# Blank rows for all expert slots written ahead of time from SBUF, in place of counted tails from a DRAM tile

## The edit

`slot_in` is filled with blank rows over its whole length (800 tiles of 128 rows in 80 copies of ten tiles, and the 15 spare tiles in four copies) from `blank_row`, an SBUF tile [128, 4, 258], by ScalarE's queue, two copies after each chunk's edge lists and zero fill. One copy of ten tiles is 10 x 128 x 1,032 bytes = 1.32 MB; all of them are 105.7 MB, the spare tiles 2.0 MB. GpSimd waits for all copies before its first scatter into `slot_in`. The DRAM tensor `blank` and its three writes, the addresses of the tails (a matmul, an operation of VectorE, a semaphore) and the sixteen tail copies (eight on each of two queues) are gone. The source of the zero fills is the first 256 columns of `blank_row` in place of an own tile of 896 columns, so the fills of windows 0 and 1 have runs of 224 numbers where they had 896.

```diff
--- before.py
+++ after.py
@@ -34,7 +34,6 @@
 LEAD = 4
 ZAHEAD = 6
 ZS = 6
-ZEROS = 7 * P
 assert COLS * P >= NE and SUB * TWIN <= 1024
 
 
@@ -139,8 +138,11 @@
 NSLOT = X * CAP + SPARE * P
 ROW = D + 2
 XR = 8
-FILLS = X + SPARE
-MROWS = 2 * NP + FILLS * P
+SETS = 4
+MROWS = 2 * NP + SETS * P
+BLANK = 10
+BLANKS = [(t, BLANK, (t * P // CAP) % SETS, 0) for t in range(0, X * CAP // P, BLANK)] + [(X * CAP // P, SPARE, 0, 1)]
+assert CAP // P % BLANK == 0
 assert STEPS <= P
 
 FG = 6
@@ -211,7 +213,6 @@
         ends0 = dram("ends0", (3, END0), I32)
         ends1 = dram("ends1", (3, END1), I32)
         slot_in = dram("slot_in", (NSLOT, ROW))
-        blank = dram("blank", (FILLS * P, ROW))
         moe_out = dram("moe_out", (MROWS, D))
 
         RING = SLOTS * PIECE * P
@@ -298,13 +299,13 @@
         step_cmp = used[:, P + 2 * X:P + 3 * X]
         step_cum = used[:, P + 3 * X:P + 4 * X]
         step_row = used[0:1, 2 * P:4 * P].bitcast(I32)
-        fill_row = used[0:1, 4 * P + 2 * D:4 * P + 2 * D + X].bitcast(I32)
         gamma_sb = used[:, 4 * P:4 * P + D]
         beta_sb = used[:, 4 * P + D:4 * P + 2 * D]
         idx_tmp = sb("idx_tmp", [P, 3, FIRST], I32)
         spare_at = sb("spare_at", [P, 2, FIRST], I32)
 
-        zeros = sb("zeros", [P, ZEROS])
+        blank_row = sb("blank_row", [P, SETS, ROW])
+        zeros = blank_row[:, 0, 0:D]
         ident = sb("ident", [P, P])
         below = sb("below", [P, P])
         ones = sb("ones", [P, P])
@@ -334,9 +335,9 @@
         pos_f = sb("pos_f", [P, 4])
         pos_t = [sb(f"pos_t{b}", [P, 4], I32) for b in range(2)]
         ids = sb("ids", [P, W, 2], I32)
-        fill_ids = sb("fill_ids", [P, FILLS], I32)
         step_f = sb("step_f", [P, 4])
         done = sb("done", [P, 1])
+        trash = sb("trash", [P, SETS], I32)
 
         s_src = sb("s_src", [P, 1], I32)
         s_dst = sb("s_dst", [P, 1], I32)
@@ -411,11 +412,9 @@
         counted = sem("counted")
         tiles_ready = sem("tiles_ready")
         cumulated = sem("cumulated")
-        tails_known = sem("tails_known")
         steps_found = sem("steps_found")
         steps_turned = sem("steps_turned")
         steps_ready = sem("steps_ready")
-        blank_out = sem("blank_out")
         slots_blank = sem("slots_blank")
         w2_in = sem("w2_in")
         xs_in = sems("xs_in", XR)
@@ -470,19 +469,21 @@
                     target = e[:, k, 0:n].bitcast(F32) if k == 2 else e[:, k, 0:n]
                     eng.dma_start(target, view).then_inc(ext_in[c % 3], 16)
 
-        def fill_window(eng, w, run=224):
+        def fill_window(eng, w):
+
+            run = 224
             wait(eng, zeroed[w % ZS], 16 * (w // ZS))
             eng.dma_start(adj_w[w, :, 0:W * P].rearrange("p (a b) -> p a b", b=run),
                           over(zeros[:, :], 0, [[0, W * P // run], [1, run]])).then_inc(zeroed[w % ZS], 16)
 
-        def blank_spare(eng):
-
-            eng.dma_start(slot_in[X * CAP:NSLOT, :], blank[X * P:FILLS * P, :]).then_inc(slots_blank, 16)
-
-        def blank_tail(eng, e):
-
-            at = eng.value_load(fill_row[0:1, e:e + 1], min_val=e * CAP, max_val=e * CAP + CAP - P)
-            eng.dma_start(slot_in[bass.ds(at, P), :], blank[e * P:(e + 1) * P, :]).then_inc(slots_blank, 16)
+        def blank_slots(eng, k):
+
+            t, n, b, step = BLANKS[k]
+            if step:
+                for m in range(0, n, SETS):
+                    eng.dma_start(rows_of(slot_in, t + m, min(SETS, n - m)), blank_row[:, 0:min(SETS, n - m), :]).then_inc(slots_blank, 16)
+            else:
+                eng.dma_start(rows_of(slot_in, t, n), over(blank_row[:, b, :], 0, [[0, n], [1, ROW]])).then_inc(slots_blank, 16)
 
         def piece_of(v, s0, s1):
             return adj_w[v, :, s0 * P:s1 * P]
@@ -531,11 +532,6 @@
             sp.wait_ge(x_in[LGS - 1], 32)
             for w in range(2, ZAHEAD):
                 fill_window(sp, w)
-            sp.dma_start(blank[:, 0:D].rearrange("(e p) d -> p e d", p=P), zeros[:, 0:D].unsqueeze(1).to_broadcast([P, FILLS, D])).then_inc(blank_out, 16)
-            with nc.allow_non_contiguous_dma("one number per row"):
-                sp.dma_start(blank[:, D:D + 1].rearrange("(e p) d -> p e d", p=P), fill_ids[:, :].bitcast(F32).unsqueeze(2)).then_inc(blank_out, 16)
-                sp.dma_start(blank[:, D + 1:ROW].rearrange("(e p) d -> p e d", p=P), zeros[:, 0:FILLS].unsqueeze(2)).then_inc(blank_out, 16)
-
 
             sp.wait_ge(slow_known, 1)
             slow = sp.value_load(slow_i[0:1, 0:1], min_val=0, max_val=1)
@@ -590,11 +586,8 @@
 
 
             sp.wait_ge(a_used, take())
-            sp.wait_ge(tails_known, 1)
-            for e in range(X // 2):
-                blank_tail(sp, e)
             sp.wait_ge(steps_ready, 1)
-            sp.wait_ge(slots_blank, 16 * (X + 1))
+            sp.wait_ge(slots_blank, 16 * (X * CAP // P // BLANK + -(-SPARE // SETS)))
             for b in range(3):
                 sp.wait_ge(tok_scattered[b], 16 * sum(2 * tok_shape(i)[1] for i in range(b, PAIRS, 3)))
             for s in range(STEPS):
@@ -633,7 +626,7 @@
             pool.iota(row_id[:], [[0, 1]], base=0, channel_multiplier=1, allow_small_or_imprecise_dtypes=exact).then_inc(iotas, 1)
             pool.iota(slot_base[:], [[CAP, X]], base=0, channel_multiplier=0, allow_small_or_imprecise_dtypes=exact).then_inc(iotas, 1)
             pool.iota(ids[:], [[P, W], [NP, 2]], base=0, channel_multiplier=1, allow_small_or_imprecise_dtypes=exact).then_inc(iotas, 1)
-            pool.iota(fill_ids[:], [[P, FILLS]], base=2 * NP, channel_multiplier=1, allow_small_or_imprecise_dtypes=exact).then_inc(iotas, 1)
+            pool.iota(trash[:], [[P, SETS]], base=2 * NP, channel_multiplier=1, allow_small_or_imprecise_dtypes=exact).then_inc(iotas, 1)
 
             pool.wait_ge(slow_known, 1)
             slow = pool.value_load(slow_i[0:1, 0:1], min_val=0, max_val=1)
@@ -663,6 +656,7 @@
                         pool.indirect_dma_start(adj[:, :], bass.IndirectOffsetOnAxis(ap=idx_all[:, col:col + 1], axis=0),
                                                 tot_all[:, col:col + 1], None).then_inc(put[c % 4], 16)
 
+            pool.wait_ge(slots_blank, 16 * (X * CAP // P // BLANK + -(-SPARE // SETS)))
             for i in range(PAIRS):
                 b = i % 3
                 pool.wait_ge(tok_placed, i + 1)
@@ -689,7 +683,7 @@
                 act.dma_start(base_row[:, :], bass.AP(dst.tensor, dst.offset + FIRST * P, [[NE, 1], [LC * P, W - 1]])).then_inc(dst_in, 16)
             act.wait_ge(fills, 2)
             for w in range(2):
-                fill_window(act, w, ZEROS)
+                fill_window(act, w)
             act.wait_ge(fills, 3)
             for w in range(2):
                 act.wait_ge(zeroed[w], 16)
@@ -745,18 +739,20 @@
                     if c == W - 1:
                         act.wait_ge(ends1_copied, 64)
                     load_ext(act, c)
-                act.wait_ge(blank_out, 48)
-                blank_spare(act)
+                act.wait_ge(consts_ready, 1)
+                for k in range(len(BLANKS)):
+                    blank_slots(act, k)
             with act.Else():
+                act.wait_ge(consts_ready, 1)
+                per_chunk = -(-len(BLANKS) // (W - LEAD - 4))
                 for c in range(LEAD + 1, W):
                     if c == W - 1:
                         act.wait_ge(ends1_copied, 64)
                     load_ext(act, c)
                     if c + 1 < W:
                         fill_window(act, c + 1)
-                    if c == LEAD + 8:
-                        act.wait_ge(blank_out, 48)
-                        blank_spare(act)
+                    for k in range(per_chunk * (c - LEAD - 1), min(per_chunk * (c - LEAD), len(BLANKS))):
+                        blank_slots(act, k)
 
 
             def tok_root(i):
@@ -810,9 +806,6 @@
                                           bias=b1_sb[:, bass.ds(e * FH + c, 1)])
                 last.then_inc(h_kept, 1)
 
-            act.wait_ge(tails_known, 1)
-            for e in range(X // 2, X):
-                blank_tail(act, e)
             act.wait_ge(steps_ready, 1)
             for s in range(4):
                 load_w1(act, s, expert_of(act, s))
@@ -845,7 +838,7 @@
             dve.memset(dst_all[96:CK, CL:CL + CHALO], PAD_DST)
             dve.drain()
             dve.memset(done[:], 0.0).then_inc(fills, 1)
-            dve.memset(zeros[:], 0.0).then_inc(fills, 1)
+            dve.memset(blank_row[:, 0, :], 0.0).then_inc(fills, 1)
             dve.memset(G[:, W - 1, :], 0.0).then_inc(fills, 1)
             dve.memset(ones[:], 1.0)
             dve.memset(bad[:], 0.0)
@@ -854,6 +847,9 @@
             dve.tensor_scalar(tri_eye[:, X:2 * X], diff_id[0:X, 0:X], 0.0, None, ALU.is_equal)
             dve.tensor_scalar(tri_eye[:, 0:X], diff_id[0:X, 0:X], 0.0, None, ALU.is_le)
             dve.tensor_scalar(below[:], diff_id, 0.0, None, ALU.is_lt)
```

(7 more changed lines are left out.)

## What the kernel has to compute

```python
h = layernorm(x)                                   # x: (6250, 256)
for k in range(2):                                 # two hops
    h = segment_sum(edge_val[:, None] * h[edge_src], edge_dst)   # 206,250 edges
    output = output + h @ W[k]
x = x + output + bias
t = layernorm(x)
topk_vals, topk_idx = top_k(t @ gate_w + gate_b, 2)              # 16 experts
moe = sum over the two: softmax(topk_vals) * (relu(t @ w1[e] + b1[e]) @ w2[e] + b2[e])
x = x + layernorm(t + moe) * gamma + beta
```

## The kernel as it stood

| | before |
|---|---|
| time, median of 3 | 3071.77 us (3069.9 to 3073.55) |
| profiled execution | 3072.89 us, span 3071.1 us |
| TensorE matmul busy | 2759.3 us (90%) |
| GpSimd busy | 1772.9 us (58%), of it 1555.5 us in 1,612 scatters into `adj` |
| VectorE / ScalarE busy | 1292.7 us (42%) / 363.2 us (12%) |
| DMA | 571.69 MB, mean 186 GB/s; SyncE's queue 366.61 MB, ScalarE's 174.10 MB, GpSimd's 28.66 MB |
| zero fills on ScalarE's queue | 45 of 3,136 KB, median 15.2 us from issue to landing |
| chain that ended last | PE 83%, issue 8%, DVE 4%, all else 1% or less each |

### Its profile

One profiled execution on the slowest core, in us unless ns is written; L12 is line 12 of the kernel. 1 busy time (PEld: TensorE's weight loads), 2 busy tenths in 40 slices (PEclk: granted clock), 3 DMA queues, 4 the chain that ended last, 5 costly groups with the idle time before them and its releaser, 6 DMA issues.

```text
span 3071.1 us, 36074 instructions
## 1 busy us (share of the span) xinstructions
PE 2759.3 (90%) x11084; PEld 1930.7 (63%) x11084; DVE 1292.7 (42%) x3118; ACT 363.2 (12%) x950; POOL 1772.9 (58%) x1835
## 2 busy tenths in 40 slices
PE   3997777788999999999999999999799977999986
PEld 1475555556656665566555555444588867999974
DVE  7566434444455545343444433200244332433338
ACT  2600000000000000000000000000244332333320
POOL 4777777777777777777777777770032231322220
PEclk9998888899999999999999999999899988999997
DMA  9797555565665665656655563221655538888865
GB/s 277 149 319 233 200 190 176 165 191 167 200 201 181 193 211 173 199 170 197 186 173 173 163 185 97 85 83 49 216 165 164 171 112 243 249 243 252 248 202 193
DMA packets 495648, 571.69 MB, mean 186 GB/s; under 512 B 92312, under 2 KB 402789, under 8 KB 495170
## 3 DMA queue, kind: packets, MB, share of 16 engines
q1 hardware_dynamic: 242408, 366.61, 39.0%
q10 hardware_dynamic: 190954, 174.10, 18.6%
q0 software_dynamic: 62096, 28.66, 3.7%
HBM read 372.78 MB, written 200.57 MB: 187 GB/s over the span
## 4 chain that ended last, share of the span: by engine, by line
PE 83%; issue 8%; DVE 4%; DMA 1%; DVEq 1%; POOL 1%; ACT 1%; SPq 1%; ACTq 0%; POOLq 0%
PE row L1281 34%; PE row L1284 17%; PE col L1294 9%; PE row L1384 7%; PE col L1393 6%; PE col L1307 6%; PE row L1244 2%; PE eq L1375 1%; POOL slot_in L673 1%; DVE room L1222 0%; DVEq L1214 0%; DVE room L1025 0%; DVE stats L1195 0%; PE row L1336 0%; DMA room<-moe_out 0%
## 5 line engine op out<-in xcount | busy, mean ns | idle before, releaser
L663 POOL DMA_INDIRECT adj<-tot_all,idx_all x1612 | 1555.5, 965 | 519.4 <-issue 490.9
L1281 PE MATMUL row<-room 128*128 128x512 f32 x2352 | 1055.8, 610 | 135.7 <-issue 135.0
L1281 PEld LDWEIGHTS row<-room 128*128 128x128 f32 x2352 | 459.2, 196 | 707.1 <-issue 705.2
L1284 PE MATMUL row<-room 128*128 128x256 f32 x2450 | 538.5, 380 | 4.4 <-DMA room<-adj 4.4
L1284 PEld LDWEIGHTS row<-room 128*128 128x128 f32 x2450 | 466.6, 190 | 89.5 <-issue 28.2
L1025 DVE TENSOR_TENSOR room<-row,room 128x256 f32<-128x256 f32 x49 | 20.8, 425 | 993.1 <-PE row L1284 993.1
L679 POOL DMA_INDIRECT moe_out<-room x113 | 120.5, 1066 | 323.5 <-DVE room L1182 319.4
L673 POOL DMA_INDIRECT slot_in<-room,pos_t x98 | 95.5, 975 | 359.6 <-DVE pos_t L1121 336.8
L1307 PE MATMUL col<-room 128*128 128x256 f32 x1254 | 291.5, 391 | 8.0 <-DMA room<-adj 7.3
L1294 PE MATMUL col<-room 128*128 128x256 f32 x1196 | 266.8, 381 | 15.8 <-DVE room L1025 15.8
L1307 PEld LDWEIGHTS col<-room 128*128 128x128 f32 x1254 | 241.0, 195 | 41.3 <-issue 8.7
(11 more groups left out here) (178 smaller groups left out, 1614.9 us busy)
## 6 DMA issues: line engine op xcount, KB each, us to landing
room<-adj SPq DMA_DIRECT2D x422, 448.0 KB, 4.9
adj<-zeros ACTq DMA_DIRECT2D x45, 3136.0 KB, 15.2
room<-in_L_ffn_w SPq DMA_DIRECT2D x109, 512.0 KB, 4.5
adj<-tot_all,idx_all POOLq DMA_INDIRECT x1612
room<-adj SPq DMA_DIRECT2D x159, 128.0 KB, 3.0
room<-adj SPq DMA_DIRECT2D x45, 384.0 KB, 3.4
room<-slot_in SPq DMA_DIRECT2D x113, 129.0 KB, 3.5
room<-in_L_ffn_b SPq DMA_DIRECT2D x113, 128.0 KB, 4.3
```

What stands on the lines that cost most here:

```text
L663: pool.indirect_dma_start(adj[:, :], bass.IndirectOffsetOnAxis(ap=idx_all[:, col:col + 1], axis=0), tot_all[:, col:col + 1], None).then_in ...
L1281: last = pe.matmul(row_bank[w % 2][:, :].rearrange("p (h d) -> p h d", h=2), block_, yz(s), start=(s == 0), stop=(s == W - 1))
L1284: last = pe.matmul(row_bank[w % 2][:, D:2 * D], block_, yz(s)[:, 1, :], start=(s == 0), stop=(s == W - 1))
```

## Expected

It took TensorE to wait for GpSimd's scatters from 500 to 1000 us and to be busy almost without a gap from 1300 us. The sum: 3071.8 - 6.5 + 1.5 = 3066.8 us; predicted 3067 us, range 3058 to 3081 us.

## Timing with the edit

The kernel now needs 1.5% more time.

| | before | after |
|---|---|---|
| time, median | 3072.66 us (3069.9 to 3073.99) | 3116.83 us (3116.43 to 3117.87) |
| ratio | | 1.0147, 95% interval 1.0132 to 1.0163 |
| span of the profiled execution | 3071.1 us | 3114.7 us |
| TensorE matmul busy | 2759.3 us | 2785.1 us |
| DMA | 571.69 MB, ScalarE's queue 174.10 MB at 18.6% | 671.16 MB, ScalarE's queue 278.72 MB at 32.0% |

The kernel became 44 us slower (1.5%). The first fence is the timeline of the kernel after at the turn to the experts, then at GpSimd's start; it answers to the earlier trace rows.

A forecast was written before the change was run, and what follows sets the result against it.

The forecast's parts named there:

- The turn to the experts: From routing to experts: first `slot_in` load no longer behind the tail copies, 6 us off the path, perhaps 0.5 us more.
- The DMA share while `adj` is built: While `adj` is built, copies add 64 GB/s on top of 182, a DMA share of about 0.8.
- That delay before TensorE's waits for scatters end is absorbed: From 180 to 220 us DMA is full already, but TensorE idles later anyway, so delay there costs nothing.
- The way in which the time could end on the other side: Copies starve TensorE about 0.3 us in each of 41 windows, 12 us; start 3 us more: 3082 us; slower by over 0.2%: 0.23.
- a share of about 0.8, which eight ring slots should carry: While `adj` is built, eight ring slots were to carry loads beside two more copies per window; no cost in the sum.
- The 1 us for late scatters: At the last window for which TensorE waits, scatters landing later were allowed 1 us.
- the start: GpSimd's first scatter waits for zeros of windows 0 and 1; runs a quarter as long were allowed 0.5 us.

## Review

### Why the prediction was wrong

**The main cause.** The blank copies run into TensorE's column jobs of one block in windows 16 to 25. (A column job multiplies blocks of a pair of windows, loaded by one DMA into one ring slot.) The copies go out behind a zero fill of 3.2 MB in the middle of each row. Before, that fill was all but done when the row ended; with 2.64 MB of copies behind it the DMA engines stay full for some 10 us more, right through the column jobs. In those windows a job multiplies one block in each of two windows, 0.89 us of TensorE (ten jobs took 8.87 us), but takes a whole ring slot. So eight slots hold 7 us of work, while a load that TensorE waited for took 11.1 us to land, and the ring ran dry: the ten jobs took 16.05 us. Between the sums of rows 16 and 26 the kernel lost 56.6 us, 48.0 us of it stayed to the end of the sparse product, and the turn to the experts gave 6.75 us back: 3116.8 us against 3072.7 us. With the same copies issued near the start of each row, where TensorE multiplies each block by 512 columns in place of 256 and the kernel before had DMA at 0.23 and 0.20, the kernel took 3071.3 us (ten runs), and its profiled execution was 0.4 us late at the end of the sparse product. With no copies during rows 17 to 25 it took 3077.7 us. With column jobs of three blocks the copies in their old place cost 6.6 us in place of 44.

**What was right.** The turn to the experts: predicted were 6 us because the first load no longer waits behind the tail copies, and 0.5 us from a load that meets no tails. The load went out 4.66 us after the last scatter in place of 10.80, and from its issue to TensorE's first product it took 5.44 us in place of 6.05; together 16.85 us became 10.1. The DMA share while `adj` is built: predicted about 0.8, measured 0.80 to 0.86. That delay before TensorE's waits for scatters end is absorbed: row 5 came 13.2 us late and row 16 3.0 us. The way in which the time could end on the other side was the one that happened, TensorE starving in bursts, but it was sized as 0.3 us in each of 41 windows, 12 us; it was 5.7 us in the mean of ten, and nothing in the ten last windows in which copies ran.

**The step that failed** is "a share of about 0.8, which eight ring slots should carry": the sum put the ring's part at nothing, and the 1 us in it was for late scatters. The measured size was 48 us. The share was right and said nothing, for it is a mean over a window in which DMA is full for a part and nearly idle for the rest: in one window of the kernel before it reads 1.01, 0.23, 0.20, 0.98, 1.03, 0.40 in six stretches of 6 us. What had to be asked was what TensorE does in the part into which the longer burst grows, and how much work the ring holds there. The page before had the sign of it: 159 loads from `adj` of 128 KB beside 422 of 448 KB, all with one slot each.

**The 1 us for late scatters** was not seen as a loss of its own in the change, where TensorE was late already. With the copies of rows 17 to 25 moved to later windows it was: TensorE was in time there, three copies ran while it waited for window 27, the loads of that window went out 8.7 us later than before, and 9.1 us stayed.

**A smaller term** was the start: 0.5 us were allowed for the shorter runs of the first two zero fills. GpSimd's first scatter came at 34.7 us where it had come at 30.3. With the copies at the row's start, the long runs put back took the kernel from 3071.3 to 3066.7 us, ten runs each (ratios to before 0.9987 to 1.0006 and 0.9975 to 0.9995), so this term is about 4.5 us. With the copies in the middle of the row it can't be told from the spread.

**In sum** 48.0 us later at the last row, 0.2 us more up to the last token scatter, 6.75 us less at the turn, and 2.2 us more from the experts' first product to the end (525.3 us, 523.1 before): 43.6 us, the difference of the two spans. Of the last term 2.0 us fall within the first 10 us, where the granted clock stayed at 0.50 for longer, so the turn was worth about 4.8 us net. That fits the kernel with the copies at the row's start and the long runs put back, 4.9 us under the kernel before.

The Trainium skill says in DMA: Bandwidth & Descriptors, section Issuing engines are not separate DMA queues, that DMAs started by different engines run on the same 16 DMA engines and interleave. This case's trace agrees: 128 KB loads of SyncE's queue landed after a median of 3.0 us before and 6.5 us with the copies on ScalarE's queue. Landing times alone don't decide, though: with the copies at the row's start that median was still 5.4 us, and the ten column jobs took 8.87 us as before.

What stays open: how the 7 us that ten jobs lost divide between the small slots and the shorter runs of the one-block loads (512 B in place of 1,536 B), which the change of plan moved together; what part of the gain from that plan comes from windows with more time to spare; and the 13.5 us that the profiled execution with three-block jobs still lost in its rows.

### What to carry to other kernels

In this kernel background copies were free only where the stage that they run beside had slack at that moment. Read the DMA share in stretches of a few us across one window, mark where the foreground loads are smallest for the ring slots that they take, and issue the copies away from there, tied to the consumer's progress and not to whatever else the queue does. A mean share of 0.6 leaves room for more bytes, not for bytes at any time. When work is taken off a critical turn and spread over a long stage, 6.75 us won at the turn is soon outweighed by a mean of 5.7 us lost in ten windows.

### What the runs showed of the hardware

The added copies cost more DMA time than their bytes suggest. ScalarE's queue moved 174.10 MB in 18.6% of 3071.1 us before, 305 GB/s while its packets ran; what the change added, 104.62 MB, took 425 us of all engines (32.0% of 3114.7 us less the former), 246 GB/s, though its runs are 1,032 bytes and those of the fills 896. In full stretches the share reads above 1 (1.16 in the window that starved), so it counts packets whose times overlap, and the 246 GB/s are the price in this mix; no run here separates the effect of the runs' length from that of the crowding.

A starved TensorE pays twice. In one of the windows that starved, read in stretches of 6 us, the granted clock was 1.00 (2.4 GHz), fell to 0.89 in the stretch in which TensorE was busy 1.15 of 6 us, and was 0.54 in the next, close to its lower level of 1.2 GHz, in which it was busy 5.99 us. Of the 7.2 us that the ten column jobs lost there, 4.9 us were two waits; the two jobs behind the second wait took 3.78 us, where two jobs had taken 1.77. Over the whole kernel the column matmuls of the windows took 403 ns in the mean against 381 before, 26.5 us over 1,196 of them (293.3 us less 266.8), beside 40.5 us more of idle time in front of them (56.3 less 15.8); both sums hold windows in which the delay was made up again.

The same cost stood behind each of two waits of the kernel before. After 3.32 and 3.92 us without work the granted clock was 0.72 and 0.77 in the stretch of 6 us in which TensorE went on, and the next row's products took 25.11 and 25.66 us. In the changed kernel, where no wait stood ahead of them, they took 23.18 and 24.03 us.
